# Step orders of their own for the first and the last turn of a four-stage software pipeline, on one Trainium2 core

## The chip, the cores and the metric

The kernel runs on one core of one Trainium2 chip. The metric is the device time of one launch in microseconds (us), as a median over several executions; lower is better. The engines are named PE (TensorE matmuls), PEld (the loading of weights into TensorE), DVE (VectorE), ACT (ScalarE), POOL (GpSimd) and SP (SyncE, which here only issues transfers).

## The reference, cut to what matters

There are 32 independent batches, each with x of 256 x 384 and a sparse 256 x 256 matrix adj. A batch goes through a 12-head attention with a residual and a layer norm, then through two layers of a graph network, again with a residual and a layer norm. Everything is float32.

```python
# attention ("A"): q, k, v = x@Wq.T, x@Wk.T, x@Wv.T + bv, in 12 heads of 32
scores = einsum('bqhd,bkhd->bhqk', q, k) * 384**-0.5 + 2*adj
p = softmax(scores)                     # rows of zeros only give zeros
x = layernorm(x + (p @ v) @ Wo.T + bo)
# graph layers ("B"), l = 0, 1, with h = x at first
u = masked mixture of h (h Wl.T).T and h (h Wr.T).T, / sqrt(384)   # triangles of adj
e = exp(u) * adj
h = relu(norm(e / e.sum() @ (h Wlin.T + b_lin)) * ln_a + ln_b)
x = layernorm(x + h)                    # residual and final norm ("C")
```

## The kernel before, in words

**Arithmetic.** Each float32 operand is held as two parts, `_hi` and `_lo`, and a product is the sum of three matmuls. So almost every PSUM result is taken out in two steps: ACT copies it out as the hi part, and DVE subtracts that from PSUM to give the lo part. A PSUM bank is free again once the lo part is done.

**Stages and turns.** A batch passes four stages, N, A, B and C. Turn k works on batch k in stage N, on k-1 in A, on k-2 in B and on k-3 in C. There are 35 turns, 0 to 34. Turns 0, 1, 2 and 31 to 34 are written out ("fixed"), and turns 3 to 30 are one loop body (28 turns). Turn 0 has stage N alone, turn 1 has N of batch 1 and A of batch 0, turn 33 has B of batch 31 and C of batch 30, turn 34 the last C.

**Steps.** The work is cut into named steps. `XT` transposes x (PE), splits it (ACT, DVE) and has SP load the next x. `QK m` computes a third of q and k; SP then copies it, 12 transfers of 64 KB, into `stack`, where the score matmuls read it. `V` makes v. `S h` is the score matmul of head h (PE), the addition of adj with the row extreme (DVE, L1008), two folding sums (POOL, L1202 and L1207) and the exponentials (ACT, L810). `F h` is DVE's last sum of the fold (L1015), `N c` the row factors of four heads, `R c` their transposes. `T h` transposes the probabilities (PE), with hi and lo taken out by ACT (L822) and DVE (L1044), and `PV h` multiplies them with v. `OV c` and `H c` take out and split a third of the heads' outputs, `O` is the product with Wo, `LN` the layer norm. In stage B: `AT` transposes adj (POOL then makes the masks), `ht l` transposes h, `m l c` computes a third of two products (hi by ACT L889, lo by DVE L1092), `lin l` the linear part (L896, L1098), `u l c` the scores of the graph layer (DVE masks them at L1108), `e l` the exponentials times adj, `ctx l` the product of both, `z` and `zc` its normalisation, `keep` a copy of x1 for the residual. Stage C has `affine` on POOL (L1235, L1237), `residual` on DVE (L1144 to L1154) and `store`.

**What sets the order.** The table `ORDERS` holds one list of steps per engine (SP, PE, ACT, DVE, POOL). Every engine walks its list once a turn, in that order and never otherwise, and skips steps whose batch does not exist (`steps`). All data dependencies are semaphores.

**Banks.** `A_BANK` and `B_BANK` give each PSUM user one of 8 banks. Before a user's first matmul, `bank_free` looks up the user that had the bank before it in PE's order, and waits for the instruction that frees it: for `m`, `T`, `XT`, `QK`, `V` and `lin` the lo part by DVE, for `O` the sum with the residual, for `R c` the product `ot_sum` (L1060).

**Weights.** 30 slices of the ten weight matrices are split into hi and lo. Six are made ahead of turn 0; the others ("W" steps) are worked in behind the `QK` steps of turns 0 and 1.

**First batch.** Its three sets of q and k parts lie in three buffers, `qk_part`, `pt_hi` and `pt_lo`, so that none waits for the copies of another. Half of the 12 copies of each set are issued by SP, the other half by ACT (L791 and what follows it). ACT's first `T` writes `pt_hi` and so waits until the sets in `pt_hi` and `pt_lo` are copied:

```python
if h == 0 and first:
    for g in range(2, PAIRS):
        act.wait_ge(stacked[g], 16 * 6)
```

## Time and profile before

| what | us |
| --- | --- |
| median of 3 runs | 2127.93 |
| lowest and highest of them | 2125.78, 2131.29 |
| profiled execution, its own time | 2129.02 |
| its span, first to last instruction | 2127.3 |
| PE busy | 2037.9 |
| PEld busy | 1976.3 |
| DVE busy | 1720.6 |
| ACT busy | 1292.2 |
| POOL busy | 929.4 |

The granted TensorE clock averages 0.982 of full speed. Matmuls overlap, so a PE that counts as busy may still start its matmuls further apart than it could: the time between the starts of two matmuls says more than the busy share. A timeline row reads: start, duration, engine, line, operation, output and inputs, count, and in brackets the idle time before it with what ended it.

### The profile page before, as it was taken

To read this page: it belongs to the slowest core of one execution; us is meant where nothing else is said; L and a number is where in the kernel's file an instruction comes from. 1 tells how busy PE (TensorE), PEld (TensorE's weight loads), DVE (VectorE), ACT (ScalarE), POOL (GpSimd) and SP (SyncE) were. 2 spreads that over 40 slices of the span, in tenths; PEclk is the share of its full clock that TensorE was granted. 3 is DMA by queue.
4 is the path that set the end of the run, shared out by engine and by line. 5 is a ranking of instruction groups with operands and counts; after the bars stand their busy time and mean duration, and the time that the engine had idled before them with its cause. 6 is when DMAs were issued, how large, how long until landed. Compare 5 with 4: busy or idle time off the path is not lost.

```text
span 2127.3 us, 49799 instructions
## 1 busy us (share of the span) xinstructions
PE 2037.9 (96%) x14454; PEld 1976.3 (93%) x14454; DVE 1720.6 (81%) x5228; ACT 1292.2 (61%) x3423; POOL 929.4 (44%) x1483
## 2 busy tenths in 40 slices
PE   6799999999999999999999999999999999999985
PEld 5799999999999999999999999999999999999984
DVE  4678888888888888888888888888888888888863
ACT  3566666666665666665666665666666566666542
POOL 2234544434444434444444444444444443444431
PEclk8799999999999999999999999999999999999987
DMA  5322222322221232222232222232222223222200
GB/s 154 100 60 69 62 61 50 76 72 61 65 63 46 75 76 59 69 62 58 58 76 64 69 62 59 52 76 70 63 63 63 47 76 76 57 69 56 56 7 15
DMA packets 141391, 136.90 MB, mean 64 GB/s; under 512 B 22564, under 2 KB 141352, under 8 KB 141352
## 3 DMA queue, kind: packets, MB, share of 16 engines
q1 hardware_dynamic: 139912, 135.24, 25.2%
q10 hardware_dynamic: 1440, 1.18, 0.3%
q8 instruction: 19, 0.31, 0.1%
q14 instruction: 20, 0.16, 0.0%
HBM read 48.24 MB, written 12.58 MB: 29 GB/s over the span
## 4 chain that ended last, share of the span: by engine, by line
PE 43%; issue 23%; DVE 17%; POOL 11%; ACT 2%; SPq 1%; DVEq 1%; POOLq 0%; DMA 0%; ACTq 0%
PE bank L538 6%; PE bank L539 6%; PE bank L543 6%; PE bank L528 4%; PE bank L529 4%; PE bank L530 4%; PE bank L614 4%; POOL um L1229 3%; DVE prob L1008 3%; POOL half_sum L1202 2%; DVE m_lo L1092 2%; PE bank L691 2%; DVE pt_lo L1044 2%; POOL quarter_sum L1207 2%; PE bank L640 2%
## 5 line engine op out<-in xcount | busy, mean ns | idle before, releaser
L1202 POOL TENSOR_TENSOR half_sum<-prob 128x256 f32<-128x256 f32 x384 | 290.5, 756 | 295.6 <-DVE nmax L1008 281.2
L810 ACT ACTIVATE prob<-prob,nmax 128x256 f32<-128x256 f32 x768 | 379.9, 498 | 19.9 <-POOL half_sum L1202 19.9
L1207 POOL TENSOR_TENSOR quarter_sum<-half_sum 128x128 f32<-128x128 f32 x384 | 184.8, 481 | 348.7 <-DVE asum L1015 330.6
L538 PE MATMUL bank<-h_hi,w_hi 128*128 128x256 f32 x1152 | 301.2, 290 | 12.2 <-DVE m_lo L1092 8.6
L1008 DVE CUSTOM_DVE_ANT_0 prob<-bank,adj_in 128x256 f32<-128x256 f32 x768 | 288.8, 415 | 5.6 <-issue 1.8
L539 PE MATMUL bank<-h_hi,w_lo 128*128 128x256 f32 x1152 | 292.2, 283 | 0.0
L1044 DVE TENSOR_TENSOR pt_lo<-bank,pt_hi 128x512 fp32r<-128x512 f32 x384 | 259.3, 682 | 5.0 <-ACT pt_hi L822 4.0
L822 ACT ACTIVATE pt_hi<-bank 128x512 fp32r<-128x512 f32 x384 | 220.8, 592 | 53.6 <-PE bank L624 43.0
L889 ACT ACTIVATE m_hi<-bank 128x512 fp32r<-128x512 f32 x192 | 114.8, 598 | 212.5 <-PE bank L543 144.6
L538 PEld LDWEIGHTS bank<-h_hi,w_hi 128*128 128x128 f32 x1152 | 218.7, 190 | 20.7 <-DVE m_lo L1092 15.8
L624 PE MATMUL bank<-ident,prob 128*128 128x128 f32 x1536 | 218.5, 275 | 4.4 <-ACT prob L810 4.4
L539 PEld LDWEIGHTS bank<-h_hi,w_lo 128*128 128x128 f32 x1152 | 218.6, 190 | 0.0
L543 PE MATMUL bank<-h_lo,w_hi 128*128 128x256 f32 x1152 | 200.1, 282 | 0.0
L624 PEld LDWEIGHTS bank<-ident,prob 128*128 128x128 f32 x1536 | 182.7, 142 | 9.5 <-ACT prob L810 5.1
L614 PE MATMUL bank<-stack 96*128 96x256 f32 x768 | 168.6, 303 | 9.4 <-DVE v_both L995 5.8
L1092 DVE TENSOR_TENSOR m_lo<-bank,m_hi 128x512 fp32r<-128x512 f32 x192 | 131.3, 684 | 56.6 <-ACT m_hi L889 56.6
L640 PE MATMUL bank<-pt_lo,v_both 128*128 128x256 f32 x768 | 165.0, 296 | 8.8 <-DVE pt_lo L1044 6.1
L637 PE MATMUL bank<-pt_hi,v_both 128*128 128x256 f32 x768 | 169.0, 302 | 3.2 <-DVE heads L1055 3.2
L543 PEld LDWEIGHTS bank<-h_lo,w_hi 128*128 128x128 f32 x1152 | 164.2, 189 | 0.0
L1229 POOL TENSOR_TENSOR um<-um,adjT 128x256 f32<-128x256 f32 x128 | 93.0, 748 | 154.9 <-ACT um L902 154.9
L1055 DVE TENSOR_TENSOR heads<-bank,heads_lo 64x256 f32<-64x256 f32 x192 | 80.1, 417 | 92.7 <-ACT heads_lo L834 91.2
L538 PE MATMUL bank<-xt_hi,w_hi 128*128 128x256 f32 x576 | 149.8, 288 | 0.3 <-ACT xt_hi L779 0.3
(154 smaller groups left out, 5888.5 us busy)
## 6 DMA issues: line engine op xcount, KB each, us to landing
stack<-qk_part SPq DMA_DIRECT2D x1122, 64.0 KB, 2.0
xin<-in_x_dram SPq DMA_DIRECT2D x32, 384.0 KB, 4.1
x<-in_x_dram SPq DMA_DIRECT2D x32, 384.0 KB, 3.1
out_dram<-cz SPq DMA_DIRECT2D x32, 384.0 KB, 4.5
adj_in<-in_adj_dram SPq DMA_DIRECT2D x32, 256.0 KB, 2.6
um<-in_adj_dram SPq DMA_DIRECT2D x32, 256.0 KB, 2.6
prob<-in_L_gnn_Wq_dram SPq DMA_DIRECT2D x3, 192.0 KB, 2.4
prob<-in_L_gnn_Wk_dram SPq DMA_DIRECT2D x2, 192.0 KB, 4.4
```

The costliest lines, as they stand in the source:

```text
L538: pe.matmul(o, lh, rh, start=k == 0, stop=False)
L539: pe.matmul(o, ll, rh, start=False, stop=False)
L543: mm = pe.matmul(o, lh, rl, start=False, stop=k == len(terms) - 1)
L614: mm = pe.matmul(bank[bank_of(f"S{h}")][:, n * N:(n + 1) * N], stack[0:SR, 0, h, n * P:(n + 1) * P], stack[0:SR, 1, h, :], start=True, sto ...
L624: mm = pe.transpose(bank[bank_of(f"P{h}")][:, kt * N + n * P:kt * N + (n + 1) * P], prob[:, h // 2 % 2, h % 2, n, kt * P:(kt + 1) * P], id ...
L640: mm = pe.matmul(o, v_pair(kt, g, i), pt_lo[:, 2 * i + kt, :], start=False, stop=i == 1 and kt == NT - 1)
L810: act.activation(p, p, ACT.Exp, bias=nmax[:, h, n:n + 1], scale=-1.0, accum_out=esum[:, h, n:n + 1]).then_inc(s_exp, 1)
L822: act.activation(pt_hi[:, 2 * (h % 2):2 * (h % 2) + 2, :], bank[bank_of(f"P{h}")][:, :].rearrange("p (k n) -> p k n", k=NT), ACT.Copy).the ...
L1008: dve.tensor_tensor_reduce(prob[:, h // 2 % 2, h % 2, n, :], bank[bank_of(f"S{h}")][:, n * N:(n + 1) * N], adj_in[:, n, :], -2.0, 3.0e38, ...
L1044: dve.tensor_tensor(pt_lo[:, ks, :], bank[bank_of(f"P{h}")][:, :].rearrange("p (k n) -> p k n", k=NT), r32(pt_hi[:, ks, :]), ALU.subtract) ...
L1202: pool.tensor_tensor(half_sum[:, :, :], scores[:, :, 0:N // 2], scores[:, :, N // 2:N], ALU.add).then_inc(s_half, 1)
L1207: pool.tensor_tensor(quarter_sum[:, :, :], half_sum[:, :, 0:N // 4], half_sum[:, :, N // 4:N // 2], ALU.add).then_inc(s_fold, 1)
```

## The change

Four things change. Steps keep what they do.

1. `ORDERS`, which now holds for all turns but two, is rearranged on all five engines. On PE, `ht 0` comes ahead of `PV 1`, `XT` ahead of `S 4`, `S 6` ahead of `lin 0`, `m 0 2` directly behind `m 0 1`; in the second half `m 1 0`, `m 1 1` and `m 1 2` follow each other, `lin 1` moves from behind `m 1 0` to behind `PV 9`, and `S 1` from behind `u 1 2` to just ahead of `ctx 1`. DVE gets `residual` and `F 2` ahead of `XT`, and at the turn's end `F 1` ahead of `O`. POOL makes the masks (`AT`) behind `S 6` instead of `S 3`, and `keep` earlier. SP loads the next x (`XT`) behind `adj`.
2. Turn 1 walks a list of its own, `FIRST_TURN` (PE starts with `XT`, and has `QK 0` in place 10 of 45, `QK 2` directly ahead of `O`), and turn 33 walks `LAST_TURN` (PE's order there stays what it was; DVE has `residual` behind `lin 0`, ACT `AT` ahead of `zc`, POOL `AT` first and `keep` last). `bank_free` looks back through the lists of the turns before.
3. `O 0` uses bank 0 in place of bank 2.
4. For the first batch's third set, the one in `pt_lo`, SP issues all 12 copies and ACT none.

```diff
             "dve": [
...
-                ("zc",), ("V",), ("T", 0), ("T", 1), ("S", 2), ("S", 3), ("ht", 0), ("S", 4), ("XT",), ("F", 2),
-                ("residual",), ("m", 0, 0), ("S", 5), ("F", 3), ("lin", 0), ("S", 6), ("N", 0), ("F", 4),
+                ("zc",), ("V",), ("T", 0), ("T", 1), ("S", 2), ("S", 3), ("ht", 0), ("S", 4), ("residual",),
+                ("F", 2), ("XT",), ("m", 0, 0), ("S", 5), ("F", 3), ("lin", 0), ("N", 0), ("S", 6), ("F", 4),
...
-        A_BANK = {"XT0": 2, "XT1": 3, "QK0": 1, "QK1": 3, "QK2": 2, "V0": 0, "V1": 1, "O0": 2, "O1": 1, "AT": 2, "R0": 0, "R1": 1, "R2": 0,
+        A_BANK = {"XT0": 2, "XT1": 3, "QK0": 1, "QK1": 3, "QK2": 2, "V0": 0, "V1": 1, "O0": 0, "O1": 1, "AT": 2, "R0": 0, "R1": 1, "R2": 0,
...
-        USERS = [(u, stage(step)) for step in ORDERS["pe"] for u in units(*step)]
-        B_BANK = [u for u, _ in USERS if u not in A_BANK]
+        def orders_of(eng, body, fixed):
+
+            turn = FIRST_TURN if fixed and body == 1 else LAST_TURN if fixed and body == B + 1 else ORDERS
+            return turn[eng]
+
+        def users_of(body, fixed):
+
+            return [(u, stage(step)) for step in orders_of("pe", body, fixed) for u in units(*step)]
+
+        B_BANK = [u for u, _ in users_of(0, False) if u not in A_BANK]
...
-            for name, *arg in ORDERS[eng]:
+            for name, *arg in orders_of(eng, body, fixed):
...
                         for j in range(PER):
-                            if first and j % 2:
+                            if first and c < HC - 1 and j % 2:
                                 continue
...
-                        if first:
+                        if first and m < HC - 1:
                             act.wait_ge(qk_lo, m + 1)
```

**Place 1: DVE in the loop, behind `S 4`.** L980 (now L1047) is `XT`, L1144 to L1154 (now L1211 to L1221) is `residual`, L1015 (now L1082) is `F 2`, and L1092 (now L1159) the lo part of `m 0 0`. Before:

```order
L979 ISA
L980 TENSOR_TENSOR xt_lo<-bank,xt_hi 128x512
L979 REGISTER_ALU
L980 TENSOR_TENSOR xt_lo<-bank,xt_hi 128x256
L1015 TENSOR_REDUCE asum<-quarter_sum 128x2
L1143 REGISTER_ALU
L1144 SCALAR_TENSOR_TENSOR cz<-cz,x_res 128x384 x2
L1149 BN_STATS stat_f<-cz 128x6 x2
L1152 BN_AGGR stat_f<-stat_f 128x2 x2
L1154 TENSOR_SCALAR factors_of<-stat_f 128x2
L1091 ISA
L1092 TENSOR_TENSOR m_lo<-bank,m_hi 128x512
```

After:

```order
L1210 REGISTER_ALU
L1211 SCALAR_TENSOR_TENSOR cz<-cz,x_res 128x384 x2
L1216 BN_STATS stat_f<-cz 128x6 x2
L1219 BN_AGGR stat_f<-stat_f 128x2 x2
L1221 TENSOR_SCALAR factors_of<-stat_f 128x2
L1082 TENSOR_REDUCE asum<-quarter_sum 128x2
L1046 ISA
L1047 TENSOR_TENSOR xt_lo<-bank,xt_hi 128x512
L1046 REGISTER_ALU
L1047 TENSOR_TENSOR xt_lo<-bank,xt_hi 128x256
L1158 ISA
L1159 TENSOR_TENSOR m_lo<-bank,m_hi 128x512
```

The residual and `F 2` have moved ahead of the split of x; the lo part of `m 0 0` has the same work ahead of it.

**Place 2: DVE at the end of the loop body, with the banks' numbers.** L1066 (now L1133) adds the residual to the two halves of `O`, L1015 (now L1082) is `F 1`. Before:

```order
L1133 BN_AGGR stat_b<-stat_b 128x2 x2
L1063 ISA
L1066 TENSOR_TENSOR x1<-bank2,x1 128x384
L1068 BN_STATS stat_a<-x1 128x6
L1066 TENSOR_TENSOR x1<-bank1,x1 128x384
L1068 BN_STATS stat_a<-x1 128x6
L1071 BN_AGGR stat_a<-stat_a 128x2 x2
L1073 TENSOR_SCALAR factors_of<-stat_a 128x2
L1015 TENSOR_REDUCE asum<-quarter_sum 128x2
L1078 TENSOR_SCALAR x1<-x1,stat_a,factors_of 128x384 x2
```

After:

```order
L1200 BN_AGGR stat_b<-stat_b 128x2 x2
L1082 TENSOR_REDUCE asum<-quarter_sum 128x2
L1130 ISA
L1133 TENSOR_TENSOR x1<-bank0,x1 128x384
L1135 BN_STATS stat_a<-x1 128x6
L1133 TENSOR_TENSOR x1<-bank1,x1 128x384
L1135 BN_STATS stat_a<-x1 128x6
L1138 BN_AGGR stat_a<-stat_a 128x2 x2
L1140 TENSOR_SCALAR factors_of<-stat_a 128x2
L1145 TENSOR_SCALAR x1<-x1,stat_a,factors_of 128x384 x2
```

`F 1` has moved ahead of both halves of `O`, and `O 0` reads bank 0.

**Place 3: SP in the start, from the last bias row to the next stack copies.** Before:

```order
L413 DMA stack<-pt_lo 32x2x256 x6
L461 DMA a_col<-in_L_gnn_ln_a_dram 128x3x1
L463 DMA b_col<-in_L_gnn_ln_b_dram 128x3x1
L465 DMA a_row<-in_L_gnn_ln_a_dram 128x384
L466 DMA b_row<-in_L_gnn_ln_b_dram 128x384
L448 DMA x_res<-in_L_gnn_W_left_dram 128x384 x2
L448 DMA cz<-in_L_gnn_W_left_dram 128x384
L448 DMA cz<-in_L_gnn_W_right_dram 128x384
L448 DMA um<-in_L_gnn_W_right_dram 128x384 x2
L506 DMA x<-in_x_dram 128x2x384
L438 DMA xin<-in_x_dram 128x2x384
L413 DMA stack<-qk_part 32x2x256 x12
```

After:

```order
L480 DMA stack<-pt_lo 32x2x256 x12
L528 DMA a_col<-in_L_gnn_ln_a_dram 128x3x1
L530 DMA b_col<-in_L_gnn_ln_b_dram 128x3x1
L532 DMA a_row<-in_L_gnn_ln_a_dram 128x384
L533 DMA b_row<-in_L_gnn_ln_b_dram 128x384
L515 DMA x_res<-in_L_gnn_W_left_dram 128x384 x2
L515 DMA cz<-in_L_gnn_W_left_dram 128x384
L515 DMA cz<-in_L_gnn_W_right_dram 128x384
L515 DMA um<-in_L_gnn_W_right_dram 128x384 x2
L480 DMA stack<-qk_part 32x2x256 x12
```

SP issues six more copies ahead of the loads of the weights, and the two loads of x have moved behind batch 1's first set of copies.

## Rows read from the trace of the kernel before

**Rows 1.** Page: the span and part 1, busy time and share.

```profile
span 2127.3 us, 49799 instructions
PE 2037.9 (96%) x14454; PEld 1976.3 (93%) x14454; DVE 1720.6 (81%) x5228; ACT 1292.2 (61%) x3423; POOL 929.4 (44%) x1483
```

**Rows 2.** Busy time by stretch: turn 1, a turn of the loop, the last turns.

```profile
core 0: us, PE busy (x) PEld busy (x) DVE busy (x) ACT busy (x) POOL busy (x), PEclk, DMA share, GB/s
36.00:96.00 60.00, 45.87 (x245) 42.15 (x244) 40.86 (x126) 36.10 (x103) 17.54 (x29) 0.75 0.49 130
...
1043.10:1106.30 63.20, 62.47 (x451) 60.80 (x451) 53.15 (x163) 39.83 (x107) 28.97 (x46) 1.00 0.26 64
...
2056.00:2127.30 71.30, 40.34 (x228) 36.83 (x226) 27.77 (x73) 16.24 (x32) 17.91 (x25) 0.76 0.03 12
```

**Rows 3.** Who waited for whom, PE alone, 104 to 1907 us (the loop).

```profile
PE bank L538 <- DVE m_lo L1092: 7.8, 28, 0.3
PE bank L614 <- DVE v_both L995: 5.2, 28, 0.2
PE bank L640 <- DVE pt_lo L1044: 5.1, 28, 0.2
```

**Rows 4.** Timeline of PE in one turn of the loop, and one row of the next.

```profile
1048.38 0.97 PE L614 MATMUL bank<-stack 96*128 96x256 f32 x4 [0.18 <-DVE v_both L995]
...
1059.71 0.38 PE L538 MATMUL bank<-h_hi,w_hi 128*128 128x256 f32 x1 [0.28 <-DVE m_lo L1092]
1059.93 0.28 PE L539 MATMUL bank<-h_hi,w_lo 128*128 128x256 f32 x1
1060.05 0.28 PE L538 MATMUL bank<-h_hi,w_hi 128*128 128x256 f32 x1
...
1073.34 0.44 PE L747 MATMUL bank<-l_hi,m_lo 128*128 128x386 f32 x1
...
1078.13 0.50 PE L640 MATMUL bank<-pt_lo,v_both 128*128 128x256 f32 x2 [0.18 <-DVE pt_lo L1044]
...
1111.61 0.97 PE L614 MATMUL bank<-stack 96*128 96x256 f32 x4 [0.18 <-DVE v_both L995]
```

**Rows 5.** Timeline of DVE in the same turn.

```profile
1051.97 1.02 DVE L1087 TENSOR_TENSOR h_lo<-bank,h_hi 128x512 fp32r<-128x512 f32 x2 [0.62 <-ACT h_hi L859]
...
1053.60 1.01 DVE L980 TENSOR_TENSOR xt_lo<-bank,xt_hi 128x512 fp32r<-128x512 f32 x2
1054.95 0.28 DVE L1015 TENSOR_REDUCE asum<-quarter_sum 128x2 f32<-128x128 f32 x1 [0.34 <-POOL quarter_sum L1207]
1055.15 1.81 DVE L1144 SCALAR_TENSOR_TENSOR cz<-cz,x_res 128x384 f32<-128x384 f32 x2
...
1058.97 0.68 DVE L1092 TENSOR_TENSOR m_lo<-bank,m_hi 128x512 fp32r<-128x512 f32 x1
...
1068.94 1.01 DVE L1108 TENSOR_TENSOR um<-bank,mask 128x384 f32<-128x384 f32 x2
```

**Rows 6.** Timeline of POOL in the same turn: the last affine.

```profile
1052.66 1.02 POOL L1237 TENSOR_TENSOR cz<-cz,b_row 128x384 f32<-128x384 f32 x1
```

**Rows 7.** Timelines of SP and ACT in the start.

```profile
33.85 3.89 SPq L413 DMA_DIRECT2D stack<-pt_lo  x6
...
30.32 3.83 ACTq L413 DMA_DIRECT2D stack<-pt_lo  x6
...
41.54 1.08 ACT L822 ACTIVATE pt_hi<-bank 128x512 fp32r<-128x512 f32 x2
```

**Rows 8.** Timeline of PE near the end of turn 1: Wlin's slices.

```profile
86.89 0.90 PE L561 MATMUL bank<-ident,cz 128*128 128x128 f32 x3 [2.37 <-DMA cz<-in_L_gnn_W_lin_dram]
```

**Rows 9.** Timelines of DVE and PE in turn 33.

```profile
2071.38 0.56 DVE L1098 TENSOR_TENSOR l_lo<-bank,l_hi 128x384 fp32r<-128x384 f32 x1 [1.14 <-ACT l_hi L896]
2073.62 0.69 DVE L1092 TENSOR_TENSOR m_lo<-bank,m_hi 128x512 fp32r<-128x512 f32 x1 [1.69 <-ACT m_hi L889]
...
2075.46 0.33 PE L528 MATMUL bank<-m_hi,h_hi 128*128 128x384 f32 x1
```

47 lines of the change are left out of this document (41 added, 6 removed), and 67 rows, old and new, of tables (FIRST_TURN, LAST_TURN, ORDERS).

## The prediction

> **What bounds the kernel now.** I read the page's busy times first, then the busy times by stretch, then who waits for whom, then single turns in the timelines. PE is busy 2037.9 of 2127.3 us, DVE 1720.6 [rows 1]. In a turn of the loop PE is busy 62.47 of 63.20 us at a granted clock of 1.00 (2.4 GHz), DVE 53.15, ACT 39.83 [rows 2]. So the loop is bound by PE, and an order can win only PE's waits. The same score matmul starts at 1048.38 in one turn and at 1111.61 in the next [rows 4]: a turn takes 63.23 us.
>
> The waits that the trace names on PE in the loop sum to 18.1 us in 28 turns, 0.65 us a turn, each time for a lo part by DVE [rows 3]. That understates them, since the matmul behind a wait is slow too: where `m 0 1` waits, its first matmul starts after 0.28 us idle and the second 0.22 us later, the third 0.12 us after that [rows 4], so 0.10 us comes on top. I count four waits a turn, all in its first half: `S 2` (0.28 us with the 0.10), `m 0 1` (0.38), the sixth matmul of `ctx 0`, which shows 0.44 us where its like take 0.34 (about 0.1), and the PV in front of `ht 1` (0.28) [rows 4]. Together about 1.05 us a turn: over the 29 turns 3 to 31, which hold all stages, that is 30 us, the most that the loop can give.
>
> Outside the loop it is another kernel. In turn 1 PE is busy 45.87 of 60.00 us at a mean clock of 0.75, so much of it at 1.2 GHz; from 2056 us to the end it is busy 40.34 of 71.30 us at 0.76 [rows 2]. There the chain of dependencies counts, not PE's work.
>
> **The change part by part.**
>
> *The loop, first half.* No instruction is added or removed; each engine's work a turn stays. What counts is when DVE gives the lo part of `m 0 0`, since `m 0 1` takes the same bank. Now that part runs from 1058.97 to 1059.65 and PE starts at 1059.71 [rows 4, 5]. DVE waited twice on the way, 0.62 us for the hi part of h and 0.34 us for POOL's fold ahead of `F 2` [rows 5]. The change puts `F 2` behind the residual, 3.8 us later (from 1055.15 to 1058.97), when the fold is long done: the 0.34 us go. It puts `ht 0` ahead of the four matmuls of `PV 1` (4 x 0.12 = 0.48 us), so DVE's wait for h shrinks by at most that; I take 0.3, as ACT has the adj copy in between. So the lo part comes about 0.64 us sooner, at 1059.0, and PE, which without its 0.38 us would start at 1059.3, no longer waits: 0.38 us won.
>
> This has two guards. `T 2` and `T 3` use the banks of `XT`, whose lo parts now come behind the residual. On DVE: residual from 1053.60 - 0.3 = 1053.3 to 1057.1, `F 2` 0.2, `XT` 1.01 [rows 5], done at 1058.3. PE comes to `T 2` eight transposes of 0.11 us ahead of `m 0 1`, at 1058.4. It fits by 0.1 us, and more for `T 2` alone, whose bank is the first of the two. Second, `ctx 0` waits for a chain that starts with `u 0` on DVE at 1068.94 [rows 5]. From 1054.95 on DVE has work without a gap, so `u 0` moves only by what DVE itself gained. The lo part of `m 0 2` stands ahead of it, and ACT can take `m 0 2` out only behind `u 0 0`, which PE now has only behind `m 0 2`; of the 0.64 us I expect 0.3 to reach `u 0`. PE can't be further ahead than that at `ctx 0`. The smaller decides: **0.3 us a turn**, between nothing (the chain doesn't move) and 0.5 (0.38 and the 0.1 of `ctx 0`). 29 turns x 0.3 = 8.7 us.
>
> *The loop, second half and the end of a turn.* PE has no named wait there. `lin 1` between `u 1 2` and `ctx 1` gives the chain of `e 1` more cover, where there was none to win. `O 0` in bank 0 waits for the product of `OV 2` (`ot_sum`), where in bank 2 it could start earlier; `S 1` ahead of `ctx 1` gives two matmuls, 0.24 us, of cover, and what `O 0` loses at its start it no longer waits at its last matmul. `F 1` ahead of `O` costs DVE 0.28 us, as `F 2` does [rows 5], or the wait for POOL's fold, mostly while `O 1` still runs. I cost the end at nothing, between -0.1 and +0.3 us a turn; the cover is `O 1`'s ten matmuls, and without it the `S 2` of the next turn would wait 0.3 us longer.
>
> *The start.* SP's six copies took 3.89 us, ACT's six 3.83 us at the same time [rows 7]. Now SP issues twelve, 7.8 us, from 33.85 to 41.6; with 2.0 us to land (the page's median for these copies) `stack` is full at 43.6. ACT's first `T` needs that, and ran at 41.54 [rows 7]: 2.1 us later. Against this ACT is free 3.83 us sooner for the weights and the exponentials. SP is 3.9 us later with the weight loads of turn 1, but drops the wait in which they stood behind `QK 0`, as `QK 0` comes early in `FIRST_TURN`. The end of turn 1 hangs on the last weights: PE waited 2.37 us for Wlin's slices [rows 8], and their loads stand on SP behind the copies of `QK 1`. If `QK 0` and `QK 1` come 3 us sooner, so do they and `O`. A floor is DVE's 40.86 us of work in 60 [rows 2], so 19 us can't be exceeded; from the other side nothing excludes a loss of the 2.1 us and one more. I take the value nearest to the row of the load, **3 us won**, with -3 and +9 as ends.
>
> *Turn 33.* DVE's residual moves from its place behind `ht 0` to behind `lin 0`, from 2071.94 on [rows 9]. It takes up to 3.8 us [rows 5], so until 2075.7 at most; the lo part of `m 0 1`, 0.69 us, which was done at 2074.31, is then done at 2076.4. PE needs its bank at 2075.46 [rows 9]. Loss 0.9 us, or 0.5 if POOL holds DVE up less: **0.7 us lost**. PE's order is the same, so nothing is won there.
>
> Sum: 8.7 + 3 - 0.7 = 11.0 us. The profiled execution took 2129.02 us, so it would take 2118.0; it stands 1.1 us above the median of the three runs, so the median would be **2117 us**.
>
> **The rivals.**
>
> *The gain dies between DVE and POOL (about 2126).* POOL's last affine runs from 1052.66 to 1053.68 [rows 6], and the residual would start at 1053.3, while `XT`, which reads PSUM, filled that time before. If the residual can't start beside it, 0.4 of DVE's 0.64 us are gone, less than the 0.3 us lost on the way to `u 0` comes through, and the loop gains nothing: 2127.9 - 3 + 0.7 = 2125.6. For it speaks that the two residual instructions take 1.81 us, 0.9 each for 384 elements a row, where a subtraction from PSUM takes 0.68 for 512 [rows 5]. The Trainium skill ("SBUF — State Buffer", section "SBUF: two separate sides") says that VectorE with two SBUF inputs and a GpSimd instruction take one port pair in turn, whole instructions at a time; by that rule this rival is what happens. Against it: the second half of the residual depends on that affine anyway, so part of the 0.4 us was never in the sum.
>
> *A new wait in the second half (slower, about 2138).* `m 1 2` shares its buffer with `m 1 0`, so ACT can take it out only when `u 1 0` is through, and in ACT's list everything behind it then stands: `S 11`, `T 9`, `T 10`. Its lo part is due at `u 1 2`. PE covers this with `u 1 1` (6 x 0.175), `S 0` (2 x 0.12), `T 9` and `T 10` (8 x 0.11), 2.2 us. The chain takes 0.6 us on ACT and 0.68 on DVE [rows 5], but DVE has `OV 1`, 1.3 us, ahead of it: 2.6 us if `OV 1` starts no sooner. Then PE waits 0.4 us and 0.1 more behind it, and `T 9`, late on ACT by as much, holds its bank against `T 11` for another 0.2: 0.7 us in 30 turns, 21 us, 2116.9 + 21 = 2138. From 0.37 us a turn on it eats the forecast's 11 us, from 0.58 on the kernel is slower by over 0.3%. For it: three `m` in a row and R 1 behind them leave ACT and DVE late with `OV 1`. Against it: DVE is busy 53 of 63 us, and its gaps lie in this half.
>
> *All waits of the first half go (about 2098).* 0.8 us in 29 turns and 8 us in turn 1: 2127.9 - 23.2 - 8 + 0.7 = 2097.4. For it: they hang together through DVE. Against it: `S 2` and the PV ahead of `ht 1` have the same steps ahead of them as before, on PE and on DVE.
>
> **How the numbers follow.** Forecast 0.48 (own range 2108 to 2124), no gain in the loop 0.20, new wait 0.20, all waits gone 0.12. The likeliest gives 2117. The range of 2101 to 2136 leaves out most of the last case and the far half of the slower one, together some 0.2. A difference of 0.3%, 6.4 us, is about what a measurement of this kernel can tell from none. Below 2121.5: of the forecast 0.43, all of the last case 0.12, of the first rival 0.02, so 0.57. Above 2134.3: most of the new wait, 0.15, and 0.02 for a start that goes wrong, so 0.17. The other 0.26 lies within.
>
> **What would show it.** Right: a turn of 62.9 us; `m 0 1` without a named wait on DVE's lo part and the wait of `S 2` as before; `O` of batch 0 ending near 93 instead of 96 us; ACT's first `T` at 43.6; in turn 33 `u 0` about 0.7 us later behind `m 0 1`. Wrong in the loop if `T 2` waits for `xt_lo`, or if PE waits ahead of `u 1 2` or `O 0`; wrong in the start if `O` of batch 0 ends later than 96.

## The result and the profile after

The changed kernel takes 2107.62 us, the median of 4 runs (2103.49 to 2108.00); the kernel before took 2126.86 us in the same job. The ratio is 0.9902 with a 95% interval of 0.9882 to 0.9921. So it is 19.2 us faster. I had forecast 2117 us, a gain of about 10 us. The profiled execution took 2107.71 us and its span is 2106.0 us, 21.3 us below the span before.

The page of the changed kernel, to be read against [rows 1]:

```profile
span 2106.0 us, 49771 instructions
...
PE 2028.2 (96%) x14454; PEld 1972.5 (94%) x14454; DVE 1674.8 (80%) x5228; ACT 1285.3 (61%) x3423; POOL 935.7 (44%) x1483
```

PE does the same 14454 matmuls. DVE does the same 5228 instructions and yet is busy 45.8 us less: some of its instructions have become shorter. In the groups of DVE's instructions, 17.0 us of this are one instruction of two elements a row behind the residual, `factors_of<-stat_f` (0.70 us in the mean before, 0.17 after); it comes up again below. The copies `heads_lo<-rsum` give 14.2 us and `m_lo<-um` 12.6 us; why was not looked into.

Busy time by stretch, the three that answer to [rows 2] (turn 1, one turn of the loop, the last 71.3 us):

```profile
29.00:89.00 60.00, 42.45 (x249) 38.96 (x250) 43.29 (x129) 36.78 (x103) 17.57 (x29) 0.83 0.54 139
1029.40:1092.10 62.70, 62.22 (x452) 60.77 (x452) 51.68 (x163) 39.65 (x106) 29.18 (x46) 1.00 0.26 65
2034.70:2106.00 71.30, 42.06 (x220) 39.07 (x220) 25.77 (x67) 15.77 (x31) 15.95 (x22) 0.72 0.03 12
```

Who waited for whom, PE in the loop (100 to 1887 us), against [rows 3]:

```profile
PE bank L707 <- DVE pt_lo L1111: 5.1, 28, 0.2
PE bank L681 <- DVE v_both L1062: 5.0, 28, 0.2
```

The 28 waits for `m`'s lo part are gone; the other two are what they were. The PE timeline shows the same places as [rows 4], in the turn that begins at 1029.40 us:

```profile
1034.68 0.96 PE L681 MATMUL bank<-stack 96*128 96x256 f32 x4 [0.18 <-DVE v_both L1062]
...
1044.68 1.03 PE L691 MATMUL bank<-ident,prob 128*128 128x128 f32 x8
1045.47 0.36 PE L605 MATMUL bank<-h_hi,w_hi 128*128 128x256 f32 x1
1045.67 0.28 PE L606 MATMUL bank<-h_hi,w_lo 128*128 128x256 f32 x1
...
1088.64 0.34 PE L814 MATMUL bank<-l_hi,m_lo 128*128 128x386 f32 x1
1089.00 0.41 PE L614 MATMUL bank<-bias_row,bias_of 128*128 128x384 f32 x1
1089.25 0.34 PE L595 MATMUL bank<-w_hi,ho_hi 128*128 128x384 f32 x1
```

`m 0 1` starts 0.79 us after the first of the eight transposes of `T 2` and `T 3`, with no wait. At the end of the turn there is a new gap: `O 0` (L614) starts 0.36 us after the matmul in front of it, where its like start 0.18 us apart.

To account for the whole span I cut every profile at one instruction, the last group of `O` (L672 before, L739 after), which ends a turn on PE. "First" is its start for batch 0, "loop" the mean distance over the 29 turns 3 to 31, "rest" what is left of the span (turn 2, turn 32 and what follows).

| kernel | first | loop | rest | span | median |
| --- | --- | --- | --- | --- | --- |
| before | 95.66 | 63.22 | 198.2 | 2127.3 | 2126.86 |
| changed | 88.63 | 62.71 | 198.6 | 2106.0 | 2107.62 |

So the loop gives 29 x 0.51 = 14.8 us, the start 7.0 us in this profile, and the rest takes 0.5 us back. In the rest two larger differences cancel: turn 32 takes 61.21 us instead of 64.47, and the stretch behind batch 31's `O` (turns 33 and 34) 74.84 instead of 71.42. Most of the second lies where the granted clock is lower. This is the stretch from 25 to 40 us behind batch 31's `O`, before and then after:

```profile
2080.90:2095.90 15.00, 9.30 (x46) 8.21 (x47) 4.66 (x14) 5.18 (x10) 1.45 (x3) 0.77 0.00 0
```

```profile
2056.20:2071.20 15.00, 8.82 (x32) 7.79 (x33) 3.97 (x13) 4.66 (x10) 1.94 (x3) 0.50 0.00 0
```

PE gets through 46 matmuls at a mean clock of 0.77, through 32 at 0.50, which is 1.2 GHz all through.

### The profile page after: what moved, and what is told of

Read it like the earlier page. It is cut to its first block, busy times and chain, and to the rows that moved or that the text cites. A ratio compares the mean times of both kernels' runs of the same rounds, so it can differ in the third digit from the quotient of the medians.

```text
span 2106.0 us, 49771 instructions
## 1 busy us (share of the span) xinstructions
PE 2028.2 (96%) x14454; PEld 1972.5 (94%) x14454; DVE 1674.8 (80%) x5228; ACT 1285.3 (61%) x3423; POOL 935.7 (44%) x1483
## 4 chain that ended last, share of the span: by engine, by line
PE 46%; issue 26%; POOL 11%; DVE 10%; ACT 3%; SPq 2%; DMA 1%; DVEq 1%; POOLq 0%; ACTq 0%
PE bank L605 8%; PE bank L606 8%; PE bank L610 8%; PE bank L681 4%; POOL um L1296 3%; PE bank L595 3%; PE bank L596 3%; PE bank L597 3%; PE bank L707 3%; POOL half_sum L1269 3%; POOL factors_of L1286 2%; PE bank L758 2%; POOL quarter_sum L1274 2%; PE bank L691 2%; DVE um L1175 2%
## 5 line engine op out<-in xcount | busy, mean ns | idle before, releaser
L1269 POOL TENSOR_TENSOR half_sum<-prob 128x256 f32<-128x256 f32 x384 | 298.4, 777 | 290.5 <-DVE nmax L1075 280.4
L605 PE MATMUL bank<-h_hi,w_hi 128*128 128x256 f32 x1152 | 296.1, 286 | 3.3 <-ACT h_hi L941 2.8
L691 PE MATMUL bank<-ident,prob 128*128 128x128 f32 x1536 | 211.6, 274 | 0.3 <-DVE pt_lo L1111 0.2
L1279 POOL TENSOR_TENSOR ho_lo<-heads,ho_hi 128x256 fp32r<-128x256 f32 x96 | 71.1, 740 | 273.9 <-ACT ho_hi L909 273.0
L681 PE MATMUL bank<-stack 96*128 96x256 f32 x768 | 162.5, 302 | 13.0 <-DVE v_both L1062 6.5
L1159 DVE TENSOR_TENSOR m_lo<-bank,m_hi 128x512 fp32r<-128x512 f32 x192 | 129.1, 686 | 25.2 <-ACT m_hi L956 25.2
L877 ACT ACTIVATION_READ_ACCUMULATOR prob<-prob,nmax 128x1 f32 x768 | 148.6, 194 | 0.0
```

What stands on the lines that cost most here:

```text
L605: pe.matmul(o, lh, rh, start=k == 0, stop=False)
L681: mm = pe.matmul(bank[bank_of(f"S{h}")][:, n * N:(n + 1) * N], stack[0:SR, 0, h, n * P:(n + 1) * P], stack[0:SR, 1, h, :], start=True, sto ...
L691: mm = pe.transpose(bank[bank_of(f"P{h}")][:, kt * N + n * P:kt * N + (n + 1) * P], prob[:, h // 2 % 2, h % 2, n, kt * P:(kt + 1) * P], id ...
L877: act.activation(p, p, ACT.Exp, bias=nmax[:, h, n:n + 1], scale=-1.0, accum_out=esum[:, h, n:n + 1]).then_inc(s_exp, 1)
L1269: pool.tensor_tensor(half_sum[:, :, :], scores[:, :, 0:N // 2], scores[:, :, N // 2:N], ALU.add).then_inc(s_half, 1)
```

## The experiments

Each starts from the changed kernel unless it says otherwise. The table gives the same three parts; medians are of as many runs as stand in brackets, ratios are to the kernel before in the same job. Where a kernel ran once, its turn of the loop counts and not its median.

| run | first | loop | rest | median (runs) | ratio, interval |
| --- | --- | --- | --- | --- | --- |
| b1_before_again | 94.06 | 63.24 | 197.9 | 2127.76 (1) | |
| e1_first_turn_off | 102.92 | 62.73 | 199.7 | 2122.49 (6) | 0.9975, 0.9963 to 0.9988 |
| e2_old_loop | 85.65 | 63.21 | 200.3 | 2121.95 (10) | 0.9975, 0.9965 to 0.9984 |
| e3_act_copies | 88.86 | 62.75 | 197.4 | 2109.95 (4) | 0.9918, 0.9901 to 0.9935 |
| e4_o0_bank2 | 85.21 | 62.56 | 199.3 | 2100.96 (4) | 0.9880, 0.9863 to 0.9896 |
| e5_last_turn_back | 86.38 | 62.61 | 196.9 | 2101.43 (4) | 0.9880, 0.9863 to 0.9896 |
| e6_dve_xt_first | 87.08 | 63.11 | 198.5 | 2117.41 (1) | |
| e7_pe_ht_behind_pv | 91.09 | 62.76 | 197.1 | 2109.93 (1) | |
| e8_v0_lo_ahead_of_ln | 90.65 | 62.38 | 198.2 | 2098.79 (4) | 0.9857, 0.9841 to 0.9874 |
| e9_pool_masks_back | 86.91 | 62.69 | 199.2 | 2105.90 (1) | |
| e10_before_dve_residual_first | 91.61 | 62.72 | 195.6 | 2108.15 (4) | 0.9913, 0.9895 to 0.9931 |
| e11_ht_ahead_of_s3 | 89.73 | 63.97 | 199.8 | 2146.44 (4) | 1.0079, 1.0062 to 1.0096 |
| e12_old_loop_residual_first | 85.45 | 62.72 | 198.1 | 2107.50 (4) | 0.9910, 0.9894 to 0.9925 |
| e13_s10_ahead_of_pv6 | 89.78 | 62.28 | 197.7 | 2092.95 (4) | 0.9838, 0.9823 to 0.9853 |
| e14_first_turn_only | 88.60 | 63.22 | 197.0 | 2123.70 (11) | 0.9979, 0.9970 to 0.9988 |

### First job: which of the four parts

**e1**: turn 1 walks the new `ORDERS`.

```diff
-            turn = FIRST_TURN if fixed and body == 1 else LAST_TURN if fixed and body == B + 1 else ORDERS
+            turn = LAST_TURN if fixed and body == B + 1 else ORDERS
```

> Turn 1 walks ORDERS, all else as in the change. In the trace of the change, the last matmul pair of batch 0's O starts at 88.63 us and before at 95.66, 7.0 us apart. Theory A, the list for turn 1 is what won them: O of batch 0 is back near 95 and the whole takes some 7 us more than the change, 2114 us. Theory B, the earlier start comes from SP issuing the third set and ACT being free: O stays near 89 and the time stays near 2108 us. The loop's turn stays 62.7 us in both.

**e2**: `ORDERS` and `O 0`'s bank are those of before; the first and last turn and the copies stay as changed.

> ORDERS and the bank of O 0 as before, FIRST_TURN, LAST_TURN and the copies as in the change. If the parts simply add up, the loop's turn is 63.2 us again, O of batch 0 ends near 88.6, and the time is the one before less 7 us, about 2120 us, less or more by what turn 32 and the tail do (turn 32 took 64.5 us before and 61.2 in the change, the stretch behind it 71.4 and 74.9). If turn 32 gained by the rearranged ORDERS, it is back at 64.5 here.

**e3**: ACT again issues half the copies of the third set.

```diff
-                            if first and c < HC - 1 and j % 2:
+                            if first and j % 2:
...
-                        if first and m < HC - 1:
+                        if first:
```

> As the change, but ACT issues half of the third set's copies again. Theory A, ACT's free 3.8 us are worth it: O of batch 0 ends 1 to 4 us later, the time is 2109 to 2112 us. Theory B, SP's six more copies (3.9 us ahead of the loads of weights, and 2.1 us on the first T) cost as much as they give: within 1 us of the change, or faster by up to 2 us.

**e4**: `O 0` back in bank 2.

```diff
-        A_BANK = {"XT0": 2, "XT1": 3, "QK0": 1, "QK1": 3, "QK2": 2, "V0": 0, "V1": 1, "O0": 0, "O1": 1, "AT": 2, "R0": 0, "R1": 1, "R2": 0,
+        A_BANK = {"XT0": 2, "XT1": 3, "QK0": 1, "QK1": 3, "QK2": 2, "V0": 0, "V1": 1, "O0": 2, "O1": 1, "AT": 2, "R0": 0, "R1": 1, "R2": 0,
```

> As the change, with O 0 in bank 2 instead of bank 0. In the change, the first matmul of O 0 starts 0.356 us after the last of ctx 1, where 0.175 is the pitch, and the next 0.25 us later: 0.26 us a turn. Theory A, that is the wait for the product of OV 2 in bank 0: in bank 2 it is gone, O 0's last matmul waits for nothing either since S 1 gives 0.24 us of cover, the turn takes 62.45 to 62.55 us and the whole 2100 to 2104 us. Theory B, the wait only moves to O 0's last matmul, where it was before (0.13 us): the turn takes 62.58 us, the whole 2104 us.

Measured: without the first turn's list the kernel is 15 us slower than the changed one (2122.49 against 2107.62), twice what theory A had, since the new `ORDERS`, walked in turn 1, ends it at 102.9 us, later than the old `ORDERS` did (95.7 and 94.1). With the old loop (e2) 5.9 us of gain are left. So the new loop order and the list for turn 1 belong together: the first makes the second needed. The copies (e3) leave the first part where it was, 88.86 against 88.63, and the intervals of the two ratios overlap: nothing that can be told from zero. The bank (e4) costs 0.15 us a turn. Of the 0.26 us that the gap took, 0.10 comes back at `S 2` of the next turn, whose waits for V grow from 5.0 to 7.9 us in 28 turns. The gap itself is gone in e4, the matmuls around the start of `O 0` are 0.18 us apart all through:

```profile
1082.84 0.34 PE L814 MATMUL bank<-l_hi,m_lo 128*128 128x386 f32 x1
1083.02 0.34 PE L614 MATMUL bank<-bias_row,bias_of 128*128 128x384 f32 x1
1083.19 0.34 PE L595 MATMUL bank<-w_hi,ho_hi 128*128 128x384 f32 x1
```

In the changed kernel bank 0 was `R 2`'s, and the product that frees it (L1127, in the third group of heads) ends just ahead of the `O 0` at 1089.00 shown above:

```profile
1088.43 0.42 DVE L1127 TENSOR_TENSOR heads<-heads,bank 128x256 f32<-128x256 f32 x1
```

### Second job: which edit wins in the loop

**e5**: on top of e4, the last turn's lists of ACT, DVE and POOL as before. DVE's:

```diff
-                ("zc",), ("ht", 0), ("m", 0, 0), ("lin", 0), ("residual",), ("m", 0, 1), ("m", 0, 2), ("store",),
+                ("zc",), ("ht", 0), ("residual",), ("m", 0, 0), ("lin", 0), ("m", 0, 1), ("store",), ("m", 0, 2),
```

> As e4 (the change with O 0 in bank 2), but in turn 33 ACT, DVE and POOL walk the order of before (ACT zc ahead of AT, DVE the residual behind ht 0, POOL affine first and keep early). PE's order is the same in both. The stretch behind batch 31's O took 71.4 us before and 74.6 in e4. Theory A, the new order of turn 33 costs it: it is back near 71.4 and the whole takes about 2098 us. Theory B, TensorE's clock costs it: PE waits in turn 33 no more than before, yet ctx 0 and m 1 0 run at 1.2 GHz, and this turns up in one execution and not in another. Then the stretch stays between 72 and 75 us.

**e6**: on DVE, the split of x ahead of `F 2` and the residual again, all else as changed.

```diff
-                ("zc",), ("V",), ("T", 0), ("T", 1), ("S", 2), ("S", 3), ("ht", 0), ("S", 4), ("residual",),
-                ("F", 2), ("XT",), ("m", 0, 0), ("S", 5), ("F", 3), ("lin", 0), ("N", 0), ("S", 6), ("F", 4),
+                ("zc",), ("V",), ("T", 0), ("T", 1), ("S", 2), ("S", 3), ("ht", 0), ("S", 4), ("XT",),
+                ("F", 2), ("residual",), ("m", 0, 0), ("S", 5), ("F", 3), ("lin", 0), ("N", 0), ("S", 6), ("F", 4),
```

> The change with DVE's XT ahead of F 2 and the residual again, in all turns that walk ORDERS. Theory A, DVE's order freed m 0 1 (the wait for POOL's fold, 0.34 us, is back in front of F 2): m 0 1 waits again, 0.2 to 0.4 us, and the turn takes 62.9 to 63.1 us. Theory B, PE's ht 0 ahead of PV 1 did it alone: the turn stays at 62.71 us.

**e7**: on PE, `ht 0` behind `PV 1` again.

```diff
-                ("V",), ("T", 0), ("T", 1), ("S", 2), ("S", 3), ("PV", 0), ("AT",), ("ht", 0), ("PV", 1), ("XT",),
+                ("V",), ("T", 0), ("T", 1), ("S", 2), ("S", 3), ("PV", 0), ("AT",), ("PV", 1), ("ht", 0), ("XT",),
```

> The change with PE's PV 1 ahead of ht 0 again. DVE gets the hi part of h 0.3 to 0.5 us later and with it all that stands behind. Theory A, both edits count: m 0 1 waits 0.1 to 0.3 us, the turn takes 62.8 to 63.0 us. Theory B, the residual and XT on DVE alone did it: 62.71 us.

**e8**: on top of e4, DVE takes the lo part of V's first half ahead of the layer norm, and the layer norm opens the next turn in place of ending this one.

```diff
-                ("zc",), ("V",), ("T", 0), ("T", 1), ("S", 2), ("S", 3), ("ht", 0), ("S", 4), ("residual",),
+                ("VA",), ("LN",), ("zc",), ("VB",), ("T", 0), ("T", 1), ("S", 2), ("S", 3), ("ht", 0), ("S", 4), ("residual",),
...
-                ("QK", 2), ("OV", 2), ("S", 1), ("ctx", 1), ("F", 1), ("O",), ("LN",),
+                ("QK", 2), ("OV", 2), ("S", 1), ("ctx", 1), ("F", 1), ("O",),
```

> e4, with DVE's lo part of V split: the half for bank 0 ahead of LN and zc, where DVE idles for POOL's power, the half for bank 1 behind zc as before; LN stands at the head of the next turn, so that the half can stand ahead of it. In the change S 2 waits for bank 0, 0.34 us at the start and 0.35 us more in the slow matmuls behind it, 0.7 us a turn. Theory A, the wait is for that half alone and what stands behind DVE's LN and zc has slack: the turn takes 61.9 to 62.1 us, the whole 2084 to 2090 us. Theory B, zc comes 0.2 us later, and the next wait (ht 0 for the bank of ctx 1, freed by ACT's zc at about 6.9 us of the turn, where PE comes at 7.0) takes the gain: the turn stays at 62.4 to 62.6 us.

Measured: e5 equals e4, 2101.43 and 2100.96: what the last turn's lists of ACT, DVE and POOL cost or win can't be told from zero. The stretch behind batch 31's `O` takes 74.91 us in e5 and 74.62 in e4, so these lists are not what makes it longer than the 71.42 of before; the lower clock goes with it, and what lowers the clock stays open.

e6 loses 0.39 of the loop's 0.51 us, but not where theory A put it. `m 0 1` starts 0.04 us after the last transpose there, without a wait. DVE's lo part of `m 0 0` comes 0.75 us later in the turn than in the changed kernel (15.34 against 14.59 us behind the turn's start), and PE pays at `PV 2`, whose third matmul needs the lo part of `T 2`. In e6, and then in the changed kernel:

```profile
1054.76 0.40 PE L704 MATMUL bank<-pt_hi,v_both 128*128 128x256 f32 x2
1055.18 0.51 PE L707 MATMUL bank<-pt_lo,v_both 128*128 128x256 f32 x2
```

```profile
1050.05 0.40 PE L704 MATMUL bank<-pt_hi,v_both 128*128 128x256 f32 x2
1050.29 0.40 PE L707 MATMUL bank<-pt_lo,v_both 128*128 128x256 f32 x2
```

The two rows start 0.42 us apart in e6 and 0.24 in the changed kernel, 0.23 more in the mean of the turns, and the matmul behind is 0.10 later still. The list of waits names none of this; only the starts show it.

e7 loses 0.05 us, so `ht 0`'s place, to which I had given 0.3 us of DVE's time, is worth next to nothing to PE. In e8 PE no longer waits for V at `S 2`, and the turn is 0.18 us shorter than in e4; part of it is given back at `S 3`, whose start is 0.39 us behind the matmul ahead of it (0.25 in the changed kernel), and at the transposes of h, where theory B had put a wait. It was the fastest so far, though short of the 61.9 to 62.1 us of theory A.

### Third job: the cause on DVE

**b1**: the kernel before, unchanged.

> The kernel before, unchanged, to see how far its parts move from one execution to the next. Theory (the loop's turn is fixed, the two ends move with TensorE's clock): a turn of the loop within 0.02 us of 63.22, while the end of O of batch 0 (95.66 us in the first profile) and the stretch behind the last full turn (71.42 us) may move by some us, as they did between experiments with the same code there (85.2 to 91.1 and 73.4 to 75.2). Rival (the ends are set by the order of the steps alone): 95.7 and 71.4 again, within 0.5 us.

**e9**: POOL makes the masks behind `S 3` again.

```diff
-                ("affine",), ("S", 2), ("S", 3), ("S", 4), ("residual",), ("S", 5), ("keep",), ("S", 6), ("AT",),
+                ("affine",), ("S", 2), ("S", 3), ("AT",), ("S", 4), ("residual",), ("S", 5), ("keep",), ("S", 6),
```

> The changed kernel with POOL's masks again behind the sums of S 3. Theory (DVE's small instruction behind the residual took 0.70 us in the mean instead of 0.17 because POOL's work ran beside it, and with the masks moved it no longer does; DVE's lo part of m 0 0 comes 1.3 us sooner, of which I had foreseen 0.64): the turn of the loop rises from 62.71 to between 62.9 and 63.1, the mean of the factors_of<-stat_f instruction to 0.4 us or more, and PE waits again at PV 2 or m 0 1 for a lo part. Rival (the 1.3 us come from the residual's and F 2's place on DVE alone): 62.7 within 0.05, and the small instruction stays near 0.17.

**e10**: the kernel before with this one edit.

```diff
-                ("zc",), ("V",), ("T", 0), ("T", 1), ("S", 2), ("S", 3), ("ht", 0), ("S", 4), ("XT",), ("F", 2),
-                ("residual",), ("m", 0, 0), ("S", 5), ("F", 3), ("lin", 0), ("S", 6), ("N", 0), ("F", 4),
+                ("zc",), ("V",), ("T", 0), ("T", 1), ("S", 2), ("S", 3), ("ht", 0), ("S", 4), ("residual",), ("F", 2),
+                ("XT",), ("m", 0, 0), ("S", 5), ("F", 3), ("lin", 0), ("S", 6), ("N", 0), ("F", 4),
```

> The kernel before, with one edit: on DVE the residual and F 2 stand ahead of the split of x. Theory (this one edit frees m 0 1's bank in time, and the rest of the new loop order adds little): the turn falls from 63.22 to between 62.7 and 62.9 us, m 0 1 without a wait, time 2112 to 2118 us, ratio 0.992 to 0.996. Rival (it needs POOL's masks out of the way too, since DVE waits for POOL's affine and shares its port with the masks): the turn stays above 63.0, time 2121 or more.

**e11**: on top of e8, PE's `ht 0` between `S 2` and `S 3`.

```diff
-                ("V",), ("T", 0), ("T", 1), ("S", 2), ("S", 3), ("PV", 0), ("AT",), ("ht", 0), ("PV", 1), ("XT",),
+                ("V",), ("T", 0), ("T", 1), ("S", 2), ("ht", 0), ("S", 3), ("PV", 0), ("AT",), ("PV", 1), ("XT",),
```

> The fastest version so far (O 0 in bank 2, the lo part of the first half of V ahead of the layer norm), with PE's transposes of h between S 2 and S 3. Theory (S 3 waits for the second half of V's lo part, done at 5.39 us of the turn, and AT then waits for T 0's lo part; 0.7 us of transposes in between cover both, 0.3 to 0.45 us a turn): turn 61.95 to 62.15 us against 62.38, time 2086 to 2092. Rival (the transposes wait themselves, for the norm that ends at 4.36 us and for the bank, or ACT takes h out later than S 4 needs): 62.3 to 62.5, time 2096 to 2101.

Measured: b1 has the loop's turn at 63.24 us, as the theory had it, and the start moved by 1.6 us without any edit (94.06 against 95.66); the stretch behind batch 31's `O` did not move (71.47 against 71.42).

e10 is the answer to the loop. One swap on DVE gives a turn of 62.72 us, all that the whole change gives (62.71), and 2108.15 us, the time of the changed kernel and 4 us under the low end of my expectation. PE's order is the same as before here, so the two can be laid side by side matmul by matmul: in the mean of 28 turns e10 is level with the kernel before up to `m 0 1`, 0.52 us ahead from there on, and 0.50 ahead at the turn's end. Its PE waits in the loop and the timeline at `m 0 1`:

```profile
PE bank L614 <- DVE v_both L995: 5.2, 28, 0.2
PE bank L640 <- DVE pt_lo L1044: 5.0, 27, 0.2
```

```profile
1047.80 1.04 PE L624 MATMUL bank<-ident,prob 128*128 128x128 f32 x8
1048.59 0.36 PE L538 MATMUL bank<-h_hi,w_hi 128*128 128x256 f32 x1
1048.79 0.29 PE L539 MATMUL bank<-h_hi,w_lo 128*128 128x256 f32 x1
```

What the swap does on DVE is seen in the groups by shape (count, then busy time and mean ns of one, then idle time ahead of them). Before:

```profile
L1015 DVE TENSOR_REDUCE asum<-quarter_sum 128x2 f32<-128x128 f32 x384 | 105.7, 275 | 14.4 <-POOL quarter_sum L1207 14.4
L1144 DVE SCALAR_TENSOR_TENSOR cz<-cz,x_res 128x384 f32<-128x384 f32 x64 | 57.9, 942 | 3.9 <-POOL cz L1237 3.9
L1154 DVE TENSOR_SCALAR factors_of<-stat_f 128x2 f32<-128x2 f32 x32 | 22.4, 700 | 1.1
```

and in e10:

```profile
L1015 DVE TENSOR_REDUCE asum<-quarter_sum 128x2 f32<-128x128 f32 x384 | 106.3, 277 | 2.9 <-POOL quarter_sum L1207 2.9
L1144 DVE SCALAR_TENSOR_TENSOR cz<-cz,x_res 128x384 f32<-128x384 f32 x64 | 50.5, 829 | 3.9 <-POOL cz L1237 3.9
L1154 DVE TENSOR_SCALAR factors_of<-stat_f 128x2 f32<-128x2 f32 x32 | 5.4, 169 | 1.1
```

The wait ahead of `F` falls by 11.5 us in 32 turns, 0.36 each, as forecast. But a tiny instruction, 128x2, falls from 0.70 to 0.17 us, and the residual's two from 0.94 to 0.83 each, 0.23 a turn. Together 0.36 + 0.53 + 0.23 = 1.12 us. (The shorter residual belongs to e10: in the changed kernel its mean is 0.95 us.) The timelines of DVE and POOL in the turn of [rows 5] show why the tiny one was long; this is the kernel before:

```profile
1058.32 0.74 DVE L1154 TENSOR_SCALAR factors_of<-stat_f 128x2 f32<-128x2 f32 x1
```

```profile
1058.31 0.72 POOL L1202 TENSOR_TENSOR half_sum<-prob 128x256 f32<-128x256 f32 x1
```

POOL's sum starts 0.01 us ahead of it and ends at 1059.03; DVE's instruction ends at 1059.06. In e10 it starts at 1045.92 us, when POOL is between two instructions:

```profile
1045.92 0.17 DVE L1154 TENSOR_SCALAR factors_of<-stat_f 128x2 f32<-128x2 f32 x1
```

```profile
1045.04 0.74 POOL L1202 TENSOR_TENSOR half_sum<-prob 128x256 f32<-128x256 f32 x1 [0.16 <-POOL quarter_sum L1207]
1046.44 0.47 POOL L1207 TENSOR_TENSOR quarter_sum<-half_sum 128x128 f32<-128x128 f32 x1 [0.66 <-DVE asum L1015]
```

It stays there by itself, because POOL's next instruction waits for `F 2`, which DVE has right behind the tiny one. The Trainium skill ("SBUF — State Buffer", section "SBUF: two separate sides") says that VectorE, in a two-port mode or with two SBUF inputs, and GpSimd share one port pair, that whichever starts first holds it for its whole instruction, and that the other waits. These rows agree in time, 0.57 us late for an instruction of 0.17; in which mode DVE ran the small instruction no run here shows.

e9 refutes my theory that the masks had to go first: with them back the turn is 62.69 us and the tiny instruction stays short (0.17 us in the mean). Either edit is enough for that, as it is short in e6 too (0.17 us), which has the masks moved and DVE's old order. So a short tiny instruction alone does not make the short turn.

e11 was a clear miss, 18 us slower than before, with a new wait in 27 of 28 turns (PE, 100 to 1880 us):

```profile
PE bank L758 <- ACT cz L984: 43.9, 27, 1.6
```

`ht 0` writes the bank that `ctx 1` of the turn before had, and ACT frees it only with the normalised product (L984), which stands behind `V`, `T 0` and `T 1` in ACT's list. I had looked at what `ht 0` reads and not at the bank that it writes.

### Fourth job: do the gains add up

**e12**: the kernel before's loop with the swap, and the changed first turn, last turn and copies. **e14**: the kernel before with `FIRST_TURN` alone. **e13**: on top of e8, PE's `S 10` ahead of `PV 6`.

```diff
-                ("S", 8), ("QK", 0), ("PV", 4), ("ctx", 0), ("T", 6), ("T", 7), ("PV", 5), ("S", 9), ("PV", 6),
-                ("T", 8), ("PV", 7), ("S", 10), ("ht", 1), ("S", 11), ("QK", 1), ("m", 1, 0), ("m", 1, 1),
+                ("S", 8), ("QK", 0), ("PV", 4), ("ctx", 0), ("T", 6), ("T", 7), ("PV", 5), ("S", 9), ("S", 10),
+                ("PV", 6), ("T", 8), ("PV", 7), ("ht", 1), ("S", 11), ("QK", 1), ("m", 1, 0), ("m", 1, 1),
```

> The kernel before with the swap on DVE (residual and F 2 ahead of the split of x) and with the changed kernel's first and last turn and copies; the loop's other steps and O 0's bank are those of before. Theory (the gains add up): against before 18.5 us for the swap and 5.9 for the first turn, so about 2103 to 2105; a turn of 62.70 to 62.73 us, O of batch 0 at 85 to 91. Rival (they overlap, the early end of turn 1 being lost again behind it): 2107 to 2109, no better than the swap alone.

> The kernel before with FIRST_TURN alone: loop, last turn, O 0's bank and copies as before. Theory (turn 1's list is what wins at the start, the other two parts are near nothing): 2121 to 2123 us, ratio near 0.9975, O of batch 0 ends at 85 to 91 us, turn 63.22. Rival 1 (the copies by SP are part of it: ACT would be held up without them): 2124 or more, O of batch 0 at 91 or later. Rival 2 (the last turn's list costs what I forecast for it, or more: 0.7 to 2 us): 2119.5 to 2121.

> The fastest version so far (O 0 in bank 2, the lo part of V's first half ahead of the layer norm) with PE's S 10 ahead of PV 6. Theory (PV 6 waits 0.25 us for T 6's lo part, which the two matmuls of S 10 cover; PV 7 waits on T 7's lo part as before, as DVE does not move): the gap ahead of PV 6's third matmul goes from 0.37 to 0.12 us, but PV 7's grows by what PE is early, since T 7's lo part ends at 34.18 us of the turn either way and S 10 no longer stands behind it: a turn 0 to 0.1 us shorter, 2095 to 2099 us. Rival (the chain through DVE moves up too): 62.1 us a turn or less, 2092 or less. Rival on the other side: S 10's bank is not free and holds PE: 62.5 or more, 2102 or more.

Measured: `FIRST_TURN` alone (e14) gives 3.9 us, 0.9979; with the last turn's list and the copies (e2) 5.9 us, 0.9975: the intervals overlap almost wholly, so the first turn's list is the part that counts. The swap with it (e12) is no better by its median than the swap alone: 2107.50 and 2108.15. But the product of 0.9913 and 0.9979 is 0.9892, and e12's interval begins at 0.9894; the runs don't tell "add up" from "overlap". The spread of the first turn is one reason. Two kernels with the same list in turn 1, e12 and e7, from 0 to 91 us:

```profile
0.00:91.00 91.00, 62.64 (x374) 56.51 (x374) 57.57 (x171) 46.60 (x124) 22.60 (x43) 0.91 0.55 148
```

```profile
0.00:91.00 91.00, 64.23 (x341) 57.49 (x342) 53.86 (x160) 44.15 (x119) 21.94 (x42) 0.83 0.52 140
```

At a mean granted clock of 0.91 PE gets through 374 matmuls and turn 1 ends at 85.45 us, at 0.83 through 341 and it ends at 91.09. Whether the clock makes the turn long or a late PE makes the clock low, these rows don't tell.

e13 is the fastest kernel of the study, 2092.95 us, 34.7 us below the kernel before. The wait at `PV 6` has gone; the one at `PV 7` stayed, as the theory had it:

```profile
1057.82 0.40 PE L704 MATMUL bank<-pt_hi,v_both 128*128 128x256 f32 x2
1058.06 0.50 PE L707 MATMUL bank<-pt_lo,v_both 128*128 128x256 f32 x2
1059.43 0.50 PE L707 MATMUL bank<-pt_lo,v_both 128*128 128x256 f32 x2 [0.19 <-DVE pt_lo L1111]
```

The turn falls by the 0.10 us that was the theory's upper end, 2.9 us in all; the median fell by 5.8, more than the loop explains and more than the theory's range, but the intervals of the ratios of e8 and e13 overlap, so the excess is not shown.

## Why the prediction was right or wrong

**The loop: right in place, wrong in size, 0.3 forecast and 0.51 measured.** This is the step that failed: 0.3 us a turn, taken as the smaller of the price of `m 0 1`'s wait and of what reaches `u 0`, where both were larger. The place was the forecast's: with `F 2` and the residual in their new places DVE frees `m 0 1`'s bank in time, and PE waits there no longer, while `S 2` and the PV ahead of `ht 1` wait as before. e10 shows that this one move gives as much as the whole change. Both terms were mis-sized.

*The price of the wait.* I took 0.28 us idle from the row at 1059.71 and 0.10 for the slow matmul behind it, 0.38. By starts, in the mean of the 28 turns, `m 0 1` began 0.55 us after the last transpose before and 0.03 us after it in e10: 0.52 us. The idle time in the row counts from the modelled end of the transposes, which lies long behind the point where the next matmul could start. And the slow second matmul was no part of the wait: it comes 0.20 us after the first in e10 and in the changed kernel too (1045.47 and 1045.67), with no wait ahead. The Trainium skill ("Perfetto Trace Analysis", section "Tensor Engine Instruction (MATMUL, LD_WEIGHTS)") says that the recorded end of a matmul is an estimate; these rows show what that does to an idle time worked out from it.

*The limit of 0.3 us by the chain of `u 0`.* I had DVE gain 0.64 us and let 0.3 of it reach `u 0`. Behind the turn's start, in the mean of 28 turns, the lo part of `m 0 0` began at 15.87 us before, 14.59 in the changed kernel and 14.61 in e10, and DVE's `u 0` at 25.84, 25.15 and 25.32. So DVE gained 1.28 us in the changed kernel, and 0.69 of them reached `u 0`; the chain never held PE to 0.3. What the 0.64 lacked is mostly the tiny instruction: 0.57 us in a turn of the loop (0.74 to 0.17), spent beside POOL.

Was the surplus needed? For `m 0 1` alone 0.64 us would have been enough: the lo part would have been done at 15.91 us of the turn, and e10's `m 0 1` starts at 16.09. But e6, where the lo part comes only 0.53 us sooner than before (15.34) and `u 0` 0.27 sooner, gains 0.12 us a turn; with the 0.15 of bank 0 added back, an estimate from e4, that is 0.27. It stands near the forecast's 0.3 for its 0.64, and the 0.39 us that the changed kernel has over e6 came with another 0.75 us of DVE's time. How much of that 0.39 the tiny instruction would have bought by itself was not tested.

**`ht 0` ahead of `PV 1`: a term without effect.** DVE's wait for h did shrink, from 0.62 to 0.18 us, more than the 0.3 that I took. But DVE lost the time again beside POOL. Against e7, which differs in this step alone, the residual starts 0.30 us sooner in the changed kernel. It starts while POOL's last affine has 0.39 us to run, and its two instructions take 1.82 us; in e7 the affine has 0.11 us to run, and they take 1.56. The changed kernel:

```profile
1039.59 1.82 DVE L1211 SCALAR_TENSOR_TENSOR cz<-cz,x_res 128x384 f32<-128x384 f32 x2
```

```profile
1038.97 1.01 POOL L1304 TENSOR_TENSOR cz<-cz,b_row 128x384 f32<-128x384 f32 x1
```

and e7:

```profile
1044.06 1.56 DVE L1211 SCALAR_TENSOR_TENSOR cz<-cz,x_res 128x384 f32<-128x384 f32 x2
```

```profile
1043.15 1.02 POOL L1304 TENSOR_TENSOR cz<-cz,b_row 128x384 f32<-128x384 f32 x1
```

The lo part of `m 0 0` then begins at 14.59 us in one and at 14.61 in the other. e7 puts the edit at 0.05 us a turn.

**The guards held.** `T 2` doesn't wait for the split of x.

**The end of a turn: costed at nothing, 0.15 us lost, within my bounds of -0.1 and +0.3.** Bank 0 costs 0.15 us a turn (e4), 4.4 us in all. The rest of the new order, without the bank, is worth as much: e4's turn is 0.16 us shorter than e10's (which of its steps wins that, the 0.05 of `ht 0` apart, was not taken apart). The two cancel, which is why one swap equals the change. I had seen the wait for the product of `OV 2` and trusted `S 1` to cover it; it doesn't. A wait ahead of `O 0` was one of the signs that I had named for being wrong in the loop.

**The start: 3 us forecast, 4 to 6 us measured, within its ends.** ACT's first `T` came at 43.55 us, where I had 43.6, behind the last of SP's twelve copies:

```profile
34.22 7.73 SPq L480 DMA_DIRECT2D stack<-pt_lo  x12
```

```profile
43.55 0.60 ACT L889 ACTIVATE pt_hi<-bank 128x512 fp32r<-128x512 f32 x1 [1.56 <-DMA stack<-pt_lo]
```

The 13 profiles with `FIRST_TURN` end turn 1 at 88.0 us in the mean (85.2 to 91.1), the three with the old list at 93.8 (91.6 to 95.7): 5.8 us. By times it is 3.9 (e14) or 5.9 (e2). The mis-sized step is how much sooner the copies and the weights come. I took 3 us; SP issues the copies of `QK 0` at 50.37 us in the changed kernel and at 60.79 before, those of `QK 1` at 68.50 and 73.43, and the last loads of Wlin at 78.25 and 83.29. PE takes the last slices at 82.94 us instead of 86.89, and now waits there for DVE's `w_lo` instead of the load:

```profile
82.94 0.53 PE L628 MATMUL bank<-ident,cz 128*128 128x128 f32 x3 [1.97 <-DVE w_lo L1028]
```

One reading in my prediction was wrong without bearing on the sum: ACT's six copies (30.32 to 34.15) did not run at the same time as SP's (33.85 to 37.74), but ahead of them [rows 7]. The profile shows a busier DVE in turn 1 too (43.29 us in 60, against 40.86 in [rows 2]). What in the list brings the gain was not taken apart.

**Turn 33: 0.7 us lost in the forecast, nothing measured.** I let the residual take up to 3.8 us there, from rows of the loop. In the changed kernel POOL is idle beside it, and from its start to the end of `m 0 1`'s lo part DVE takes 3.1 us, the two residuals taking 1.02 us instead of 1.81 [rows 5]:

```profile
2047.64 1.02 DVE L1211 SCALAR_TENSOR_TENSOR cz<-cz,x_res 128x384 f32<-128x384 f32 x2
...
2050.02 0.17 DVE L1221 TENSOR_SCALAR factors_of<-stat_f 128x2 f32<-128x2 f32 x1
2050.09 0.69 DVE L1159 TENSOR_TENSOR m_lo<-bank,m_hi 128x512 fp32r<-128x512 f32 x1
```

The first matmul of `u 0 0` is at 2050.72, the one that waits for `m 0 2`'s lo part at 2053.40, 2.68 us later:

```profile
2050.72 0.34 PE L595 MATMUL bank<-m_hi,h_hi 128*128 128x384 f32 x1
...
2053.40 0.44 PE L595 MATMUL bank<-m_hi,h_hi 128*128 128x384 f32 x1 [0.43 <-DVE m_lo L1159]
```

Before, the same two were 2.68 us apart, with the same wait of 0.43 us:

```profile
2074.93 0.34 PE L528 MATMUL bank<-m_hi,h_hi 128*128 128x384 f32 x1
...
2077.61 0.44 PE L528 MATMUL bank<-m_hi,h_hi 128*128 128x384 f32 x1 [0.43 <-DVE m_lo L1092]
```

Up to `u 0` the turn lost nothing by the new list, and e5 shows nothing for the whole of it; the lower clock behind `u 0` is there with the old lists of ACT, DVE and POOL too (a mean of 0.53 in the same 15 us of e5, 0.50 in the changed kernel, 0.77 before). The residual here and the tiny instruction in the loop are one lesson: durations read beside POOL's work held POOL's share in them, and the forecast carried them to places where POOL is idle.

**The rivals.** That the gain dies between DVE and POOL happened in a small part: the time that `ht 0` gave DVE went where this rival said, into a residual beside POOL's last affine. The gain did not die with it, since the move also took the tiny instruction off POOL's work and the wait ahead of `F 2` went. The new wait ahead of `u 1 2` didn't come. Of "all waits go" one more did go in e8 and e13, by other edits.

**Sum.** 14.8 us from the loop in place of 8.7, 4 to 6 from the start in place of 3, nothing in place of 0.7 lost: 19 to 21 us, and 19.2 measured. The loop alone came out at the upper end that I gave it, 0.5 us a turn, and 2107.62 us lies just below the forecast's own range of 2108 to 2124. Still open are whether the swap and `FIRST_TURN` add up fully, and what sets the clock at the end: e10's rest (195.6 us in one profile) has turn 32 as short as in the changed kernel (61.19 us) and the stretch behind it as short as before (71.58), and no other kernel had both.

## What to carry to other kernels

Price a wait on PE by the distance between the starts of the matmuls around it, and compare it with the same pair where nothing waits; the idle time in the row was half of it here. Where a vector instruction takes longer than its size explains, look at what POOL does in the same microsecond: a change of order that takes one off the other wins time that no count of instructions shows, and one that puts it there loses it again. And when a bank is changed or a step pulled forward, ask who had that bank last and how deep in its engine's list the freeing instruction stands: that cost 0.15 us a turn in the change and 1.6 us a turn in e11.

## What the runs showed of the hardware that I had not expected

A 128x2 instruction on DVE, reading a single operand of two elements a row, took 0.17 us alone and 0.73 to 0.74 us behind a POOL sum that started 0.01 us ahead of it. The residual's two instructions of 128x384 took 1.02 us together with POOL idle and 1.81 beside its work. The first turn of one and the same list ended anywhere from 85.2 to 91.1 us, with the granted clock of the first 91 us between 0.83 and 0.91 in the two profiles shown; differences of a few us at the two ends of this kernel can't be read from one profile.
